# Latent-attention block on one core: the query stage and its border rebuilt, with half-row query passes paired on separate row halves

## The chip, the cores and the metric

One core of a Trainium2 chip. The time is device microseconds of one execution, the median of 3 runs. The engines are named as in the profile: PE (TensorE matmul) with PEld (its weight loads), DVE (VectorE), ACT (ScalarE), POOL (GpSimd), SP (SyncE, which here only issues DMAs).

## What is computed

The kernel is a block of three layers over x (64 batches of 32 tokens, 512 wide) and a context (64 batches of 257 rows, 512 wide): cross-attention of x to the context through latent projections, causal self-attention over the 32 tokens, and a quantised feed-forward layer. The change touches the cross-attention's query side and a few places around it:

```
kv_c = kv @ W_kvc
q_c = q @ W_dq
q_nope = (q_c @ W_uq).reshape(b, lq, H, HD).transpose(0, 2, 1, 3)
q_rope = (q_c @ W_qr).reshape(b, lq, H, R).transpose(0, 2, 1, 3)
k_nope = (kv_c @ W_uk).reshape(b, lk, H, HD)
v = (kv_c @ W_uv).reshape(b, lk, H, HD)
k_rope = kv_c @ W_kr
q_rope = _rope(q_rope, lq)
...
scores = (jnp.einsum('bhqd,bkhd->bhqk', q_nope, k_nope) + jnp.einsum('bhqr,bkr->bhqk', q_rope, k_rope)) * scale
...
out = jnp.einsum('bhqk,bkhd->bqhd', attn, v).reshape(b, lq, H * HD)
return out @ W_o
```

Here H = 16 heads, HD = 128, the query latent q_c is 192 wide, the key latent kv_c 128, and the rotary part R = 64. q is the layer-normed x.

## The kernel before

The 2048 tokens are 16 tiles of 128 (four batches each); four tiles are a chunk of 512 tokens. Each engine runs its own written-out list of work, in program order, and semaphores tie the lists together. The program has four blocks, one after another: `query_stage`, `key_stage`, self-attention and `feed_forward`. A block begins when every engine has ended the one before.

The query stage has two parts. **The front part** runs over the 16 tiles: DVE takes mean and variance and norms the tile (`norm_stats`, `norm_var`, `norm_tile`), POOL computes 1/sqrt, PE turns the tile (`turn`), ACT copies it out, and PE computes the latent queries (`latent`, with W_dq as the stationary side in two halves of columns, the second padded). ACT rounds the latent to the high part `qh` and DVE puts the rest into the low part `ql`. Beside that, one head's product W_uv W_o per tile goes into `wvo` (`value_product`). Then come the products W_uq W_uk per head (`product`, 8 items of 4 heads), which give the stationary weights `wn0` (the first 128 latent rows, high and low) and `wn1` (the last 64 rows, high and low stacked), and the raw weights W_qr, W_kvc and W_kr are rounded and split. Loads stand in SP's list, some behind the counts of finished products.

**The main loop** runs over 4 chunks of 4 tiles. For each tile PE makes two rotary banks of 512 columns with five passes each (`rotary_queries`, tokens as the stationary side), then four heads for the whole chunk with five passes each (`plain_queries`), then turns the rotated rotary queries (`rotary_turn`, 8 transposes). The fifth pass of a bank (L597, L608) multiplies only the last 64 latent rows of the low part, the other rows of `ql` being zero. DVE rotates (`rope`), POOL adds the two rotated halves, ACT copies banks into `qn_st` and `qr_st`, and SP stores these to `qn_d` and `qr_d` in DRAM. The block ends behind all stores.

The key stage then runs over 64 batches; it loads a batch's queries and context, splits the context into high and low parts in `cxs` (`context_high` on ACT, `context_low` on POOL), computes latent keys, scores, and values. For the first batch this is done at the start of the block. The feed-forward block ends with `turn_h` and `down` of tile 15, which nothing overlaps.

## Time and profile before

| | |
|---|---|
| median of 3 runs | 1341.43 us (1340.7 to 1343.11) |
| the profiled execution | 1343.84 us, span 1342.1 us |
| PE busy | 1274.8 us, 95% |
| DVE, ACT, POOL busy | 918.4, 825.1, 762.9 us |
| front part, main loop, border | 73.0, 123.4, 12.0 us |

### The profile page before, as it was taken

What the parts mean: (1) busy time and instruction counts of PE and PEld (TensorE: products, weight loads), DVE (VectorE), ACT (ScalarE), POOL (GpSimd) and SP (SyncE); (2) the same over time, 40 slices, a digit from 0 to 9 for tenths busy, and PEclk for the clock granted to TensorE, in tenths of its full rate; (3) what the DMA queues carried; (4) which work ended last, traced back from release to release, by engine and by line L of the source; (5) the groups of instructions that cost most, each with busy time, mean ns of one, the idle gap of its engine ahead of it and who ended that gap; (6) DMA issues with size and microseconds to landing.
All of it is one profiled execution on the core that took longest, in us unless ns stands there. A gap on an engine that the chain in (4) does not pass through costs nothing. (4 is left out here: it accounts for less than half of the span.)

```text
span 1342.1 us, 25869 instructions
## 1 busy us (share of the span) xinstructions
PE 1274.8 (95%) x8368; PEld 1038.8 (77%) x8386; DVE 918.4 (68%) x2542; ACT 825.1 (61%) x1684; POOL 762.9 (57%) x593
## 2 busy tenths in 40 slices
PE   7989995899999999999999999979999998899998
PEld 6778884799999999999999999757878776444444
DVE  6543332766666666666666666569999998788884
ACT  3434444877777777777777777334545455566665
POOL 1123335987787787787787787224545555344442
PEclk9989996999999999999999999989999999999999
DMA  7624445444344344344344343451111110000000
GB/s 240 219 84 201 204 188 191 150 142 144 122 148 143 120 148 143 120 148 143 120 148 143 120 150 113 157 205 48 48 49 68 47 48 1 8 24 23 23 16 32
DMA packets 95768, 153.90 MB, mean 115 GB/s; under 512 B 9184, under 2 KB 67424, under 8 KB 93664
## 3 DMA queue, kind: packets, MB, share of 16 engines
q1 hardware_dynamic: 95712, 153.18, 34.3%
q8 instruction: 32, 0.52, 0.2%
q14 instruction: 24, 0.20, 0.1%
HBM read 119.60 MB, written 33.55 MB: 114 GB/s over the span
## 5 line engine op out<-in xcount | busy, mean ns | idle before, releaser
L1100 PE MATMUL ps<-wvo,yt 128*128 128x512 f32 x768 | 209.4, 410 | 1.6 <-DVE yt L845 1.6
L776 POOL TENSOR_TENSOR stage<-stage,rinv 128x1024 f32<-128x1024 f32 x64 | 121.2, 1894 | 122.2 <-ACT stage L953 114.7
L1100 PEld LDWEIGHTS ps<-wvo,yt 128*128 128x128 f32 x768 | 144.2, 188 | 34.5 <-DVE yt L845 2.0
L945 ACT ACTIVATE stage<-stage,nb 128x257 f32<-128x257 f32 x256 | 128.1, 503 | 54.8 <-DVE nb L859 54.8
L1547 PE MATMUL s_ps<-self_wqkv,s_xnt 128*128 128x512 f32 x576 | 144.1, 404 | 3.1 <-ACT s_xnt L1461 1.8
L759 POOL TENSOR_TENSOR cxs<-cx,cxs 128x1028 fp32r<-128x1028 f32 x64 | 140.6, 2197 | 0.9 <-ACT cxs L933 0.8
L1547 PEld LDWEIGHTS s_ps<-self_wqkv,s_xnt 128*128 128x128 f32 x576 | 107.5, 191 | 30.1 <-ACT self_wqkv L1518 1.8
L1054 PE MATMUL ps<-kvt,qn 128*128 128x256 f32 x768 | 128.9, 290 | 0.0
L836 DVE TENSOR_TENSOR pt<-ps,pt 128x512 fp32r<-128x512 f32 x128 | 88.3, 691 | 54.9 <-ACT pt L972 53.0
L1031 PE MATMUL ps<-cxs,wkvc 128*128 128x258 f32 x768 | 104.7, 286 | 12.0 <-POOL cxs L759 12.0
L859 DVE CUSTOM_DVE_ANT_0 stage<-ps,stage 128x256 f32<-128x256 f32 x256 | 109.8, 481 | 8.6 <-issue 8.6
L1695 POOL TENSOR_TENSOR f_hq<-f_h,negmagic 128x2048 bf16<-128x2048 f32 x15 | 54.0, 3599 | 96.9 <-ACT f_h L1796 96.9
L1031 PEld LDWEIGHTS ps<-cxs,wkvc 128*128 128x128 f32 x768 | 98.8, 193 | 12.3 <-POOL cxs L759 12.3
L1054 PEld LDWEIGHTS ps<-kvt,qn 128*128 128x128 f32 x768 | 105.4, 191 | 0.0
L366 POOL TENSOR_TENSOR ln_buf<-ln_buf 128x512 f32<-128x512 f32 x32 | 41.3, 1291 | 108.7 <-DVE ln_buf L454 108.7
L1091 PE MATMUL ps<-pt,kvr 128*128 128x512 f32 x384 | 99.9, 395 | 0.3 <-ACT pt L972 0.2
L770 POOL TENSOR_TENSOR qn<-stage,qn 128x512 fp32r<-128x512 f32 x64 | 83.0, 1297 | 5.2 <-ACT qn L938 0.2
L972 ACT CAST pt<-ps 128x512 fp32r<-128x512 f32 x128 | 75.4, 590 | 17.1 <-PE ps L1078 16.8
L958 ACT CAST kvr<-ps 128x512 fp32r<-128x512 f32 x64 | 37.6, 588 | 76.2 <-PE ps L1049 76.2
L827 DVE SCALAR_TENSOR_TENSOR kp<-ps,tk 128x256 f32<-128x256 f32 x64 | 31.2, 488 | 77.7 <-PE ps L1041 77.7
L772 POOL TENSOR_TENSOR qrt<-stage,qrt 64x512 fp32r<-64x512 f32 x64 | 82.4, 1288 | 0.4 <-ACT qrt L940 0.4
L515 ACT COPY stage<-ps_q 128x512 f32<-128x512 f32 x64 | 37.7, 588 | 71.4 <-PE ps_q L608 71.4
(216 smaller groups left out, 3258.9 us busy)
## 6 DMA issues: line engine op xcount, KB each, us to landing
cx<-in_ctxT SPq DMA_DIRECT2D x64, 514.0 KB, 4.3
qn_d<-stage SPq DMA_DIRECT2D x8, 2048.0 KB, 6.3
stage<-qn_d SPq DMA_DIRECT2D x128, 128.0 KB, 2.3
stage<-qr_d SPq DMA_DIRECT2D x128, 128.0 KB, 2.8
stage<-in_Wffn SPq DMA_DIRECT2D x64, 192.0 KB, 2.9
stage<-in_Wffn SPq DMA_DIRECT2D x16, 768.0 KB, 4.7
qr_d<-ln_buf SPq DMA_DIRECT2D x16, 512.0 KB, 4.7
ln_buf<-in_x SPq DMA_DIRECT2D x16, 256.0 KB, 4.1
```

The lines of the kernel that those rows point to most:

```text
L759: pool.tensor_tensor(cxs[:, u, 1, :, 0:LK], cx[:, u, :].rearrange("p (c n) -> p c n", c=DC), cxs[:, u, 0, :, 0:LK].bitcast(F32), ALU.subtr ...
L770: pool.tensor_tensor(qn[:, u, 1, :], qn_l[:, u, :], qn[:, u, 0, :].bitcast(F32), ALU.subtract).then_inc(qnl_s, 1)
L772: pool.tensor_tensor(qrt[0:R, u, :], qr_l[0:R, u, :], qrt[0:R, u, :].bitcast(F32), ALU.subtract).then_inc(qrl_s, 1)
L776: pool.tensor_tensor(pr[:, u, :, 0:LM], pr[:, u, :, 0:LM], rinv[:, u, :].rearrange("p (a b) -> p a b", b=1).to_broadcast([P, 4, LM]), ALU. ...
L836: last = dve.tensor_tensor(pt[:, 1, k, :], (PT0, PT1)[k], pt[:, 0, k, :].bitcast(F32), ALU.subtract)
L859: last = dve.tensor_tensor_reduce(pr[:, u, g, 0:LM], S[:, g, :], mask[:, u, :], -XSCALE, pr[:, u, g, LM:LK], ALU.add, ALU.min, nb[:, u, g: ...
L945: last = act.activation(pr[:, u, g, :], pr[:, u, g, :], ACT.Exp, bias=nb[:, u, g:g + 1], scale=-1.0, accum_out=rsum[:, u, g:g + 1])
L1031: last = pe.matmul(KV[:, 0:LK + 1], wkvc[:, a, c, :], cxs[:, u, b, c, :], start=(i + c == 0), stop=(i == 2 and c == DC - 1))
L1054: pe.matmul(S[:, g, :], qn[:, u, a, g * P:(g + 1) * P], kvt[:, b, 0:LM], start=(i == 0), stop=False)
L1091: last = pe.matmul(OB, kvr[:, r, a, k, :], pt[:, b, k, :], start=(i == 0), stop=(i == 5))
L1100: last = pe.matmul(CB, yt[:, ty, b, k, :], wvo[:, a, head(k), :], start=(k + i == 0), stop=(k == H - 1 and i == 2))
L1547: last = pe.matmul(bank, xnt[:, a, c, :], wqkv[:, b, i, c, :], start=(k + c == 0), stop=(k + c == 2 + DC - 1))
```

## The change

Front part: the tokens are centred by POOL, not scaled; 1/sqrt is applied by ACT as it copies the latent out of its bank (`latent_copy`). The latent product has the turned tokens as its stationary side and all 192 columns of W_dq as the moving side, and two transposes bring it back (`latent_turn`). ACT and DVE write its rows 128 to 191 twice, on both row halves. The raw weights W_qr, W_kvc and W_kr are loaded and split during the tiles; value products begin at tile 6; the last five alternate with the first weight products; six banks in place of four serve the weight products. `wn1` and `wqr1` hold the high part on rows 0 to 63 for one head (or bank) of a pair and on rows 64 to 127 for the other.

Main loop: the rotary weights are the stationary side, so a bank holds two heads by 512 tokens and needs no turning. The fifth pass of each bank takes 64 rows only, `HIGH_ROWS[k % 2]`, and the fifth passes of four heads and of two rotary banks are issued together at a group's end. The rotation works across partitions with tables that were turned once at the start.

Border: the context of batch 0 is split during the last chunk; the query stage's end waits for all stores but the last chunk's second halves, and those are waited for inside the key stage, whose buffers in `stage` were moved out of their way. `qh` and `cxs` share one area. Feed-forward: 24 and 6 transposes of the identity stand ahead of `turn_h` and `down` of the last tile.

```diff
+def idle_turns(pe, bank, ident, count):
+    for i in range(count):
+        pe.transpose(bank[:, (i % 4) * P:(i % 4 + 1) * P], ident, ident)
...
-                sp.wait_ge(k_in, 64)
+                sp.wait_ge(k_in, 48)
                 for u in range(2):
-                    sp.wait_ge(qn_out[u], 16 * CH)
-                    sp.wait_ge(qr_out[u], 16 * TILES // 2)
+                    sp.wait_ge(qn_out[u], 16 * (CH - u))
+                    sp.wait_ge(qr_out[u], 64 * (CH - u))
...
+                    pool.tensor_tensor(xn[:, t % 2, :], xt_in[:, i, :], mv[:, i, 0:1].to_broadcast([P, D]), ALU.subtract).then_inc(xn_s, 1)
...
+                        if isinstance(c, int) and c == CH - 1 and j == 4:
+                            pool.tensor_copy(cxs[:, 0, :, :, LK:LK + 1], ident[:, 0:2 * DC].rearrange("p (a c n) -> p a c n", a=2, n=1))
+                            pool.wait_ge(cxh_s, 1)
+                            pool.tensor_tensor(cxs[:, 0, 1, :, 0:LK], cx[:, 0, :].rearrange("p (c n) -> p c n", c=DC),
+                                               cxs[:, 0, 0, :, 0:LK].bitcast(F32), ALU.subtract).then_inc(cxl_s, 1)
...
+                        dve.tensor_tensor(rc[:, u, :].rearrange("p (b q) -> p b q", q=LQ), bank, tab(0, slice(0, P)), ALU.mult)
+                        dve.tensor_tensor(rs_[low, u, :].rearrange("p (b q) -> p b q", q=LQ), bank[high], tab(1, high), ALU.mult)
+                        dve.tensor_tensor(rs_[high, u, :].rearrange("p (b q) -> p b q", q=LQ), bank[low], tab(1, low),
...
+                def latent_copy(t):
+                    u = t % 2
+                    act.wait_ge(qc_s, t + 1)
+                    after(act, qt_s, t - 1)
+                    act.wait_ge(rstd_s, t + 1)
+                    scale = rstd[:, t % 4:t % 4 + 1]
+                    act.activation(qct[:, u, 0:QC], ps[:, 6 + u, 0:QC], ACT.Identity, scale=scale)
+                    act.activation(qct[:, u, QC:2 * P], ps[:, 6 + u, P:QC], ACT.Identity, scale=scale).then_inc(qcc_s, 1)
...
+                    for c in range(DC):
+                        last = pe.matmul(ps[:, 6 + u, 0:QC], xnt[:, u, c, :], wdq[:, c, :], start=(c == 0), stop=(c == DC - 1))
...
+                for k in range(5):
+                    value_product(11 + k)
+                    if k == 0:
+                        pe.wait_ge(wuqk_in, 32)
+                    product(k)
+                for i in range(5, len(items)):
                     product(i)
...
+                def plain_tail(c, k):
+                    rows = HIGH_ROWS[k % 2]
+                    pe.matmul(ps[:, k % NBANK, :], wn1[rows, head(k), :], ql[rows, c, 1, :], start=False,
+                              stop=True).then_inc(qn_done, 1)
+
+                for c in range(CH):
                     for i in range(4):
-                        t = 4 * c + i
-                        rotary_queries(t)
+                        for j in range(2 * i, 2 * i + 2):
+                            rotary_queries(c, j)
                         for k in range(4 * i, 4 * i + 4):
                             plain_queries(c, k)
-                        rotary_turn(t)
-                for c in range(CH):
-                    chunk(c)
...
+                        for k in range(4 * i, 4 * i + 4):
+                            plain_tail(c, k)
+                        for j in range(2 * i, 2 * i + 2):
+                            rotary_tail(c, j)
...
                 load(0)
+                for u in range(2):
+                    sp.wait_ge(qn_out[u], 16 * (TILES // 4))
+                    sp.wait_ge(qr_out[u], 64 * (TILES // 4))
                 load(1)
...
-                context_high(0, 16, 0)
                 queries_high(0, 16, 0)
...
                 pair(PAIRS - 1)
+                idle_turns(pe, XT, identb, 24)
                 turn_h(TILES - 1)
+                idle_turns(pe, XT, identb, 6)
                 down(TILES - 1)
```

Where instructions stand, at three places. First PE, in the main loop, from the last head of a tile into the next tile, in the kernel before (`ps_q` is the PSUM area, `wn` the head weights, `wqr` the rotary weights):

```order
L604 MATMUL ps_q<-qh,wn 128x512
L605 MATMUL ps_q<-ql,wn 128x512
L606 MATMUL ps_q<-qh,wn 128x512
L607 MATMUL ps_q<-qh,wn 128x512
L608 MATMUL ps_q<-ql,wn 128x512
L615 MATMUL ps_q<-ident,ln_buf 128x128 x8
L593 MATMUL ps_q<-wqr,qh 128x512
```

The same place in the changed kernel (`queries_or_context` is the area that holds `qh`):

```order
L708 MATMUL ps_q<-queries_or_context,wn 128x512
L709 MATMUL ps_q<-ql,wn 128x512
L710 MATMUL ps_q<-queries_or_context,wn 128x512
L711 MATMUL ps_q<-queries_or_context,wn 128x512
L715 MATMUL ps_q<-ql,wn 128x512 x4
L701 MATMUL ps_q<-ql,wqr 128x512 x2
L694 MATMUL ps_q<-queries_or_context,wqr 128x512
```

The eight transposes are gone, and the low-row passes of six banks stand together, four L715 and two L701.

Second PE, from the last latent product to the weight products (L550 and L552 the latent product, L544 the value product, L574 the weight products), before:

```order
L550 MATMUL ps_q<-ln_buf,cx 128x128 x4
L552 MATMUL ps_q<-ln_buf,cx 128x128 x4
L544 MATMUL ps_q<-stage,wuv_st 128x512 x2
L574 MATMUL ps_q<-stage 128x128 x16
L574 MATMUL ps_q<-stage 64x128 x16
```

and in the changed kernel (L635 turns the latent, L625 is the latent product, L644 the value product, L674 the weight products):

```order
L635 MATMUL ps_q<-ident,cx 128x128 x2
L625 MATMUL ps_q<-cx,ln_buf 128x192 x4
L644 MATMUL ps_q<-stage,wuv_st 128x512
L635 MATMUL ps_q<-ident,cx 128x128 x2
L644 MATMUL ps_q<-stage,wuv_st 128x512
L674 MATMUL ps_q<-stage 128x128 x4
L644 MATMUL ps_q<-stage,wuv_st 128x512
L674 MATMUL ps_q<-stage 128x128 x4
```

Value products that stood ahead of all weight products now stand between them.

Third POOL, in the changed kernel, at the end of the last chunk and over the border, with the semaphores waited for:

```order
L403 CAST queries_or_context<-ident 128x8 [waits qr_stored1,qr_read]
L405 TENSOR_TENSOR queries_or_context<-cx,queries_or_context 128x4x257 [waits context_high]
L407 TENSOR_TENSOR ln_buf<-wuv_st 128x16x32
L407 TENSOR_TENSOR ln_buf<-wuv_st 128x16x32 [waits qr_read] x3
L319 UNCONDITIONAL_BRANCH
```

The split of the first context (L405) now stands ahead of the last four rotary additions (L407) and ahead of the border, where it stood behind it.

## Rows read from the trace of the kernel before

**Rows 1.** The page: span and busy time of each engine.

```profile
span 1342.1 us, 25869 instructions
PE 1274.8 (95%) x8368; PEld 1038.8 (77%) x8386; DVE 918.4 (68%) x2542; ACT 825.1 (61%) x1684; POOL 762.9 (57%) x593
```

**Rows 2.** Windows: length; busy PE, PEld, DVE, ACT, POOL; clock, DMA share, GB/s.

```profile
6.20:79.20 73.00, 62.88 (x417) 52.87 (x417) 46.32 (x133) 30.55 (x60) 9.07 (x18) 0.95 0.57 195
79.20:202.60 123.40, 123.35 (x608) 103.31 (x608) 43.33 (x96) 52.81 (x95) 41.31 (x32) 1.00 0.44 183
202.60:214.60 12.00, 0.02 (x1) 0.03 (x1) 0.45 (x3) 2.34 (x4) 2.55 (x4) 0.68 0.66 257
```

**Rows 3.** Timeline, front part: start, duration, engine, line, operation.

```profile
4.92 0.56 POOL L357 TENSOR_TENSOR rstd<-veps,power 128x1 f32<-128x1 f32 x1 [3.40 <-DVE veps L382]
...
9.63 1.91 PE L550 MATMUL ps_q<-ln_buf,cx 128*128 128x128 f32 x8
...
19.55 0.60 PE L536 MATMUL ps_q<-ident,ln_buf 128*128 128x128 f32 x4
...
19.98 1.06 PE L550 MATMUL ps_q<-ln_buf,cx 128*128 128x128 f32 x8
...
21.77 1.02 PE L544 MATMUL ps_q<-stage,wuv_st 128*128 128x512 f32 x2
...
55.70 1.02 PE L544 MATMUL ps_q<-stage,wuv_st 128*128 128x512 f32 x2
```

**Rows 4.** Timeline, TensorE, weight products and the first query matmul.

```profile
62.72 3.81 PE L574 MATMUL ps_q<-stage 128*128 128x128 f32 x32 [1.45 <-issue]
...
71.08 6.68 PE L574 MATMUL ps_q<-stage 128*64 128x128 f32 x32 [4.55 <-DVE wn L439]
...
79.19 0.47 PE L593 MATMUL ps_q<-wqr,qh 128*128 128x512 f32 x1 [1.43 <-issue]
```

**Rows 5.** DMA issues to 230 us: count, KB each, median us to landing.

```profile
stage<-in_WukT SPq DMA_DIRECT2D x1, 1024.0 KB, 5.1
```

**Rows 6.** Timeline, TensorE, main loop: first and last of one tile's twenty.

```profile
81.58 0.39 PE L604 MATMUL ps_q<-qh,wn 128*128 128x512 f32 x1
...
85.89 0.39 PE L608 MATMUL ps_q<-ql,wn 128*128 128x512 f32 x1
```

**Rows 7.** Lines by form, whole span: the score matmuls of self-attention, 32 rows.

```profile
L1578 PE MATMUL s_ps<-s_kt,s_qt 32*128 32x128 f32 x512 | 19.7, 292 | 0.3 <-issue 0.3
```

**Rows 8.** Lines to 420 us: add, copy and rotation of a query bank.

```profile
L366 POOL TENSOR_TENSOR ln_buf<-ln_buf 128x512 f32<-128x512 f32 x32 | 41.3, 1291 | 108.7 <-DVE ln_buf L454 108.7
L515 ACT COPY stage<-ps_q 128x512 f32<-128x512 f32 x64 | 37.7, 588 | 71.4 <-PE ps_q L608 71.4
...
L451 DVE TENSOR_TENSOR ln_buf<-ps_q,tq 128x512 f32<-128x512 f32 x32 | 22.1, 692 | 77.9 <-PE ps_q L597 53.2 <-POOL ln_buf L366 24.7
```

**Rows 9.** Timeline at the border between the query and key stages.

```profile
203.47 0.33 SPq L339 DMA_DIRECT2D qr_d<-ln_buf  x1
...
214.58 2.95 PE L1031 MATMUL ps<-cxs,wkvc 128*128 128x258 f32 x12 [12.02 <-POOL cxs L759]
...
223.13 0.55 PE L1065 MATMUL ps<-krot,qrt 128*128 128x256 f32 x1 [1.01 <-DVE krot_lo L832]
```

**Rows 10.** Waits of SP's queue, 200 to 215 us.

```profile
SPq L345 <- DMA qn_d<-stage: 5.7, 1, 5.7
```

**Rows 11.** Timeline of the last tile's down product and what precedes it.

```profile
1326.64 3.62 PE L1824 MATMUL f_y<-wt,f_hqt 128*128 128x512 bf16 x15
...
1331.70 0.45 PEld L1815 LDWEIGHTS f_ht<-stage,f_hq 128*128 128x128 bf16 x8 [1.94 <-DVE f_hq L1764]
1331.70 1.39 PE L1815 MATMUL f_ht<-stage,f_hq 128*128 128x128 bf16 x16 [1.45 <-DVE f_hq L1764]
...
1333.43 5.23 PE L1824 MATMUL f_y<-wt,f_hqt 128*128 128x512 bf16 x16 [0.34 <-ACT f_hqt L1774]
```

**Rows 12.** Windows at the end.

```profile
1333.10:1336.70 3.60, 3.27 (x8) 1.19 (x9) 0.00 (x0) 1.19 (x2) 0.00 (x0) 0.53 0.00 0
```

More of the change, by code:

```diff
@@ new lines, in _ @@
+                for t in range(TILES):
+                    if t < TILES - 2:
+                        norm_stats(t + 2)
+                        norm_var(t + 2)
+                    if t >= 3:
+                        latent_low(t - 3)
+                    if 5 <= t < 9:
+                        raw_low(t - 5)
+                    if t >= VL + 2:
+                        value_low(t - VL - 2)
+                for t in range(TILES - 3, TILES):
+                    latent_low(t)
+                    value_low(t - 5)
@@ L499, in product_high @@
                     elif what == "qn1":
[L500 to L503 removed]
+                        for k in range(2):
+                            last = act.copy(wn1[HIGH_ROWS[k], 4 * g + 2 * k:4 * g + 2 * k + 2, :].rearrange("p h c -> p (h c)"),
+                                            src[0:QC1, 256 * k:256 * k + 256])
@@ new lines, in chunk @@
+                    for k in range(16):
+                        act.wait_ge(qn_done, 16 * c + k + 1)
+                        if isinstance(c, int) and c == CH - 1 and k == 4:
+                            act.wait_ge(cx_in[0], 16)
+                            act.copy(cxs[:, 0, 0, :, 0:LK], cx[:, 0, :].rearrange("p (c n) -> p c n", c=DC)).then_inc(cxh_s, 1)
+                        if k % 8 == 0:
+                            after(act, qn_out[k // 8], 16 * c)
+                        act.copy(qn_st[:, k // 8, :, k % 8, :],
+                                 ps[:, k % NBANK, :].rearrange("p (b q) -> p b q", b=16)).then_inc(qn_cp, 1)
@@ L523, in _ @@
                 chunk(0)
-                with act.Fori(1, CH) as c:
+                with act.Fori(1, CH - 1) as c:
                     chunk(c)
+                chunk(CH - 1)
             @block.tensor
@@ L537, in turn, with latent, latent_turn @@
                     last.then_inc(xt_s, 1)
+                def latent(t):
+                    u = t % 2
+                    pe.wait_ge(xtc_s, t + 1)
+                    after(pe, qcc_s, t - 1)
+                    for c in range(DC):
+                        last = pe.matmul(ps[:, 6 + u, 0:QC], xnt[:, u, c, :], wdq[:, c, :], start=(c == 0), stop=(c == DC - 1))
+                    last.then_inc(qc_s, 1)
+                def latent_turn(t):
+                    u = t % 2
+                    pe.wait_ge(qcc_s, t + 1)
+                    if t == 0:
+                        pe.wait_ge(set_s, 6)
+                    after(pe, ql_s, t - 1)
+                    for k in range(2):
+                        last = pe.transpose(ps[:, 2 + u, k * P:(k + 1) * P], qct[:, u, k * P:(k + 1) * P], ident[:])
+                    last.then_inc(qt_s, 1)
                 def value_product(h):
@@ L991, in pair @@
                             exps(n - 1, 1 - u)
+                        if isinstance(p, int) and n == 3:
+                            for i in range(2):
+                                act.wait_ge(qr_out[i], 64 * (TILES // 4))
                         if three:
```

445 lines of the change are left out of this document (231 added, 214 removed).

## Prediction

> **What bounds the kernel now.** I read the page first, then windows cut by stage, then the timeline of TensorE inside each stage that the change touches. TensorE is busy for 1274.8 of 1342.1 us [rows 1], so what counts is how much work TensorE is given and where it stands still. The change leaves the inner loops of the key stage, self-attention and the feed-forward part as they are, so I need four places: the front part up to the first query matmul (6.2 to 79.2 us), the main loop of the query stage (79.2 to 202.6 us), the border after it (to 214.6 us), and the last tile.
>
> In the front part TensorE is busy for 62.9 of 73.0 us [rows 2]. Once it runs evenly, a tile takes (55.70 - 21.77) / 11 = 3.08 us: 0.43 us for turning it (19.55 to 19.98), 1.79 us for 16 passes of the latent product (19.98 to 21.77, or 0.112 us for a pass of 128 columns), and the rest, 0.86 us, for two passes of 512 columns of one value product, 0.43 us each [rows 3]. The rate of the plain f32 passes goes with their columns. Then the weight products wait: 1.45 us ahead of the first half, 4.55 us ahead of the second, 1.43 us before the first query matmul; and the second half takes 6.68 us where the first took 3.81 for as many passes [rows 4].
>
> In the main loop 608 instructions fill 123.35 of 123.4 us at full clock [rows 2]: nothing else limits it. From the first to the last of the twenty head passes of a tile there are 19 steps in 85.89 - 81.58 = 4.31 us, so a pass of 512 columns takes 0.227 us [rows 6]. A tile is 123.4 / 16 = 7.71 us; 30 passes make 6.81, and the 8 transposes the other 0.9.
>
> In the border TensorE does nothing for 12.0 us [rows 2, 9], because the stage ends only when all stores have landed: SP waits 5.7 us for the head queries alone [rows 10].
>
> **Front part.** The latent product now has the tokens as its stationary side and 192 columns: 4 matmuls of two passes, 8 x 192/128 x 0.112 = 1.34 us, plus 2 transposes, half of the 0.43 us of four. A tile is 0.43 + 0.22 + 1.34 = 1.99 us without a value product and 2.85 with one, against 3.08. Value products begin only at tile 6. The first tiles are slow as before, since they wait for data and the clock is low: eight latent passes take 1.91 us at 9.63 us [rows 3]. GpSimd can centre tile 0 where it now starts its power operation, at 4.92 us [rows 3]; 1.3 + 0.6 + 1.3 us later tile 1 is centred, at about 8.2. Four turns and two table transposes at the low clock (1.6 us) and eight passes of 192 columns at 1.5 x 0.24 us, with the clock rising on the way (2.6 us), put tile 2 at 12.4 us. Up to tile 5, the scaled copy on ScalarE comes between a latent product and its transpose; I allow 0.3 us of idle, so tile 6 begins at 12.4 + 4 x 2.29 = 21.6 us. Ten tiles of 2.85 us end at 50.1 us. Then the tenth value product releases the load of W_uk, which takes 5.1 us to land [rows 5]: 55.3 us with its issue. Behind it stand eight weight products of 8 passes (0.91 us each by the pass above) and four value products (0.86 us): 10.7 us, to 66.0. The raw weights are rounded and split during the tiles now, so the 4.55 us wait is gone. The 1.4 us from the last product to the first query matmul stay, since the same copy and subtraction lie there. The main loop begins at 67.4 instead of 79.2 us: **11.8 us gained**. TensorE has only about 2 us of idle ahead of W_uk; should the clock fall there, products cost up to 6.68 - 3.81 = 2.9 us more [rows 4]. Bounds: 6 (clock falls, loads are late, first tiles slower) to 15.
>
> GpSimd now centres each tile. The nearest row is its 1.29 us addition of 128x512 [rows 8]; with its small power operation it stays under 2.3 us a tile, so it is hidden. If it were not, each 0.1 us a tile would cost 1.6 us.
>
> **Main loop.** The 128 rotary transposes go, since the rotary queries come out transposed already. There are 16 groups, each with 24 full passes (5.45 us) and 6 half-row passes that alternate between rows 0 to 63 and 64 to 127 and write to different banks. No 64-row pair is in the trace; the nearest row is the 32-row score matmuls of self-attention: 512 passes of 128 columns in 19.7 us, 0.0385 us each, against 0.112 for a full one [rows 7]. So passes on different rows do overlap here. Perfect overlap by four would be 0.028; the excess, 0.0105 x 32 = 0.34 us for each block of 32, I take for entering and leaving the mode, once in each group here. Six tails then cost 3 x 0.227 + 0.34 = 1.02 us (lower bound 0.68, no switching cost; upper bound 6 x 0.227 + 0.34 = 1.70, no overlap). I take 1.02, as it is the same kind of work. A group is 6.47 us, sixteen 103.5, and **19.9 us are gained** (9 to 25).
>
> Does another engine take over at 6.47 us? VectorE has two banks of three operations; its 128x512 one takes 0.69 us [rows 8] and steps start 0.6 us apart, so 3.6 to 4.2 us. GpSimd has 2 x 1.29, ScalarE 4 x 0.59 = 2.4 us. The four head banks are freed one after another during the next eight rotary passes (1.8 us), just in time. The inserted context split (a 2.2 us GpSimd operation in the last chunk) lies in that slack.
>
> **Border.** After the last tail, VectorE rotates two banks (3.7 us), GpSimd adds the last (1.3), SP issues four stores (0.33 us each at the row's price [rows 9], double that with their short pieces), and about 1 us goes to the change of stage. The key stage starts some 8.0 us after TensorE's last pass, and its first matmul can start at once, since its context is ready: 3.9 us sooner than now. But the queries now land behind 3 MB of stores still on their way, the ScalarE work ahead of the shifted keys is in series, and the first rotary scores come no earlier than 18 to 19 us after the loop, where they now come 20.6 us after it (202.55 to 223.13 [rows 9]). **2.0 us gained** (0 to 3.9). Next late is the query DMA, where it was the context split.
>
> **Last tile.** The down product takes 5.23 us where the one before took 3.62; the clock was 0.53 meanwhile [rows 11, 12]. The 24 idle transposes, at the 0.45 / 8 = 0.056 us of the eight loads of the turn, take 1.35 us and fit before 1331.70, and 6 more fit into the 0.34 us gap. If they hold the clock, **1.6 us are gained** (0 to 1.6). The low stretch came after TensorE was idle for 1.45 us and then did transposes alone [rows 11]. The Trainium skill, "TensorE: Matmul & The Clock Gate", Part 4, says that transposes do not count as busy the way matmuls do; by it this term would be zero. No row separates the two, as that stretch also had the idle time. I keep 1.6 and make the other a rival.
>
> **Sum.** 11.8 + 19.9 + 2.0 + 1.6 = 35.3 us. The profiled execution took 1343.84 us (span 1342.1 [rows 1] and 1.7 around it), so it would take 1308.5; the median of the runs is 2.4 us below the profiled one, 1341.43, so I predict 1306.1 us.
>
> **Rivals.** (1) The half-row pairs run one after the other: 48 more passes of 0.227 us, +10.9, 1317.0. For it: two passes with 512 columns each also need two weight loads, which the trace shows only for 32 rows. Against it: rows 7. (2) The front part gives less, 6 instead of 11.8 us, because the clock falls ahead of W_uk or loads are late: 1311.9. (3) It gives more and the border its full 3.9 us: about 1300. (4) Slower: half-row passes do not overlap with anything. A pass is 0.39 us from start to end [rows 6] and a weight load 103.31 / 608 = 0.17 [rows 2]; 96 x 0.56 = 53.8 us instead of the 10.9 that I count for them, +42.9, 1349.0. It decides from 0.51 us a tail. The 0.0385 us of rows 7 speak strongly against it. (5) The transposes do not hold the clock: 1307.7, inside the first case's range. That the change does not do what it says is (1).
>
> **Chances.** Forecast 0.55 (its own range 1301 to 1311, within which rival 5 has 0.45), rival 1 0.20, rival 2 0.12, rival 3 0.10, rival 4 0.03. Leaving out some at either side gives 1299 to 1317. A measurement of this kernel can tell about 0.2%, 2.7 us, from no change. Faster by more: 0.96; within: 0.01; slower by more: 0.03.
>
> **What would show it.** In the profile after: the first query matmul near 67 us; W_uk's wait of about 2 us in place of 4.55; 480 passes in about 103.5 us, with pairs of tails starting almost together; the first key matmul about 8 us after the loop, the first rotary scores 18 to 19 us after it; the clock full in the last down product, 3.6 us long. I am wrong if tails start 0.227 us apart, or if TensorE waits for rotations or copies in the loop.

## The result, and the profile after

The changed kernel took 1318.87 us (median of 4 runs, 1317.35 to 1320.76) where the kernel before took 1341.8 beside it (4 runs). The ratio is 0.9829, 95% interval 0.9812 to 0.9846: 1.7% less time, clear of the noise. The forecast was 1306.1 us with a range to 1317, so the time lies 1.9 us above the range. A repeat gave 1318.56.

The page of the changed kernel, span and busy time, which answers to [rows 1]:

```profile
span 1315.5 us, 25288 instructions
PE 1250.8 (95%) x8175; PEld 1006.5 (77%) x8194; DVE 935.6 (71%) x2520; ACT 810.6 (62%) x1691; POOL 779.8 (59%) x609
```

Windows of the changed kernel, cut where its own stages end, with the columns of [rows 2]: front part, main loop, border up to the first key matmul.

```profile
6.20:71.80 65.60, 57.26 (x322) 45.19 (x321) 43.19 (x111) 39.00 (x99) 25.08 (x34) 1.00 0.62 213
71.80:178.12 106.32, 106.32 (x480) 78.56 (x480) 62.05 (x90) 32.24 (x62) 40.62 (x32) 1.00 0.63 207
178.12:188.68 10.56, 0.00 (x0) 0.03 (x1) 4.14 (x6) 1.62 (x4) 2.97 (x4) 0.68 0.75 262
```

Three lengths are to be held against those of [rows 2]: the front part ends at 71.80 instead of 79.20, the loop lasts 106.32 instead of 123.4, the border 10.56 instead of 12.0. Stage by stage, forecast and measured:

| stage | forecast gain | measured gain |
|---|---|---|
| front part (first query matmul) | 11.8 | 79.19 - 71.80 = 7.4 |
| main loop | 19.9 | 123.4 - 106.32 = 17.1 |
| border (first rotary scores after the loop) | 2.0 | 20.6 - 20.9 = -0.3 |
| last tile | 1.6 | 1.6 |

That is 25.8 us of the 26.6 by which the two spans differ. The medians differ by 22.9 only, since the profiled execution of before lay 2.0 us above the median of the four runs beside the changed kernel (2.4 above that of the three runs that the prediction had) and that of after 1.5 us below its own.

**Front part.** TensorE's timeline in the changed kernel (L625 latent product, L635 turn of the latent, L644 value product):

```profile
26.98 1.02 PE L644 MATMUL ps_q<-stage,wuv_st 128*128 128x512 f32 x2
...
29.05 0.41 PE L635 MATMUL ps_q<-ident,cx 128*128 128x128 f32 x2 [0.61 <-DVE ql L432]
29.30 1.47 PE L625 MATMUL ps_q<-cx,ln_buf 128*128 128x192 f32 x8
33.37 1.10 PE L644 MATMUL ps_q<-stage,wuv_st 128*128 128x512 f32 x2 [2.60 <-DVE wvo L454]
...
36.26 1.02 PE L644 MATMUL ps_q<-stage,wuv_st 128*128 128x512 f32 x2
```

From 33.37 to 36.26 an undisturbed tile takes 2.89 us, close to the 2.85 forecast. The value product at 33.37 itself stood 2.60 us for the low part (L454) of the product two before it, whose bank it needs. VectorE in the same stretch:

```profile
27.39 0.68 DVE L418 BATCH_NORM_STATS2 stats<-ln_buf 128x6 f32<-128x512 f32 x1
...
28.82 1.42 DVE L446 TENSOR_TENSOR wkvc<-stage,wkvc 128x512 fp32r<-128x512 f32 x1
30.17 0.68 DVE L418 BATCH_NORM_STATS2 stats<-ln_buf 128x6 f32<-128x512 f32 x1
...
31.60 1.02 DVE L449 TENSOR_TENSOR wkr<-stage,wkr 128x128 fp32r<-128x128 f32 x1
32.54 0.68 DVE L454 TENSOR_TENSOR wvo<-ps_q,wvo 128x512 fp32r<-128x512 f32 x1
```

and GpSimd:

```profile
28.66 1.04 POOL L390 TENSOR_TENSOR ln_buf<-ln_buf,mv 128x512 f32<-128x512 f32 x1 [1.89 <-DVE veps L426]
29.66 1.00 POOL L392 TENSOR_TENSOR rstd<-veps,power 128x1 f32<-128x1 f32 x1
31.43 1.04 POOL L390 TENSOR_TENSOR ln_buf<-ln_buf,mv 128x512 f32<-128x512 f32 x1 [0.78 <-DVE veps L426]
```

VectorE hardly rests from 27.39 to 33.1: it is behind, and the value product's low part is last in each tile's list, behind statistics and a raw split. Two things put it behind: late x tiles (six waits of L418 for in_x, 8.5 us in all, the longest, 4.1, ending at 13.68) and the four raw splits, which took 6.6 us. How much each cost is argued here; the experiments part them in part.

**Main loop.** A tail is the fifth pass of a bank, on 64 rows. One change to the half-row mode and back, TensorE, changed kernel (L711 last full pass, L715 head tails, L701 rotary tails, L694 first pass of the next group):

```profile
77.19 0.40 PE L711 MATMUL ps_q<-queries_or_context,wn 128*128 128x512 f32 x1
77.52 0.73 PE L715 MATMUL ps_q<-ql,wn 64*128 64x512 f32 x4
78.08 0.40 PE L701 MATMUL ps_q<-ql,wqr 64*128 64x512 f32 x2
78.41 0.50 PE L694 MATMUL ps_q<-queries_or_context,wqr 128*128 128x512 f32 x1
78.75 0.39 PE L695 MATMUL ps_q<-ql,wqr 128*128 128x512 f32 x1
```

From the start of the first tail (77.52) to that of the next full pass (78.41) are 0.89 us, where six full passes would take 1.39. A group is 106.32 / 16 = 6.64 us (the L694 that begins a group starts at 78.41, 85.04, 91.68 us and so on). The full passes, though, stand 0.231 us apart and not 0.227.

**Border.** SP and TensorE, changed kernel (L369 the last four rotary stores, L812 the first query load, L1134 the first key matmul, L1168 the first rotary scores; before in [rows 9]):

```profile
183.99 3.89 SPq L369 DMA_DIRECT2D qr_d<-ln_buf  x4
188.65 1.85 SPq L812 DMA_DIRECT2D stage<-qn_d  x2
```

```profile
188.68 2.92 PE L1134 MATMUL ps<-queries_or_context,wkvc 128*128 128x258 f32 x12 [10.56 <-PEq L319]
...
199.05 0.55 PE L1168 MATMUL ps<-krot,qrt 128*128 128x256 f32 x1 [1.02 <-DVE krot_lo L933]
```

**Last tile.** TensorE, then the window of the last down product (L1927; before in [rows 11, 12]):

```profile
1305.17 1.50 PE L165 MATMUL f_xt<-stage 128*128 128x128 bf16 x24
1306.78 1.38 PE L1918 MATMUL f_ht<-stage,f_hq 128*128 128x128 bf16 x16
1307.99 0.50 PE L165 MATMUL f_xt<-stage 128*128 128x128 bf16 x6
1308.73 3.40 PE L1927 MATMUL f_y<-wt,f_hqt 128*128 128x512 bf16 x15 [0.24 <-ACT f_hqt L1877]
```

```profile
1308.70:1312.10 3.40, 3.37 (x15) 1.36 (x14) 0.00 (x0) 0.66 (x1) 0.00 (x0) 1.00 0.00 0
```

The granted clock is 1.00 where it was 0.53. One of the sixteen passes of L1927 is missing from this trace; in the repeat below all sixteen are there and take 3.63 us, against 5.23 before.

### The profile page after: what moved, and what is told of

It is laid out like the page before. It is cut to its first block and busy times, and to the rows that moved or that the text cites. A ratio compares the mean times of both kernels' runs of the same rounds, so it can differ in the third digit from the quotient of the medians.

```text
span 1315.5 us, 25288 instructions
## 1 busy us (share of the span) xinstructions
PE 1250.8 (95%) x8175; PEld 1006.5 (77%) x8194; DVE 935.6 (71%) x2520; ACT 810.6 (62%) x1691; POOL 779.8 (59%) x609
## 5 line engine op out<-in xcount | busy, mean ns | idle before, releaser
L861 POOL TENSOR_TENSOR queries_or_context<-cx,queries_or_context 128x1028 fp32r<-128x1028 f32 x63 | 138.1, 2193 | 0.1
L1134 PE MATMUL ps<-queries_or_context,wkvc 128*128 128x258 f32 x768 | 104.3, 286 | 10.6 <-PEq L319 10.6
L1134 PEld LDWEIGHTS ps<-queries_or_context,wkvc 128*128 128x128 f32 x768 | 98.4, 192 | 11.0 <-issue 11.0
L1157 PEld LDWEIGHTS ps<-kvt,qn 128*128 128x128 f32 x768 | 104.8, 190 | 1.0 <-POOL qn L872 1.0
L407 POOL TENSOR_TENSOR ln_buf<-wuv_st 128x512 f32<-128x512 f32 x32 | 41.2, 1290 | 88.2 <-DVE wuv_st L508 88.2
L1194 PEld LDWEIGHTS ps<-pt,kvr 128*128 128x128 f32 x384 | 67.5, 188 | 12.6 <-DVE pt L937 0.8
```

What stands on the lines that cost most here:

```text
L861: pool.tensor_tensor(cxs[:, u, 1, :, 0:LK], cx[:, u, :].rearrange("p (c n) -> p c n", c=DC), cxs[:, u, 0, :, 0:LK].bitcast(F32), ALU.subtr ...
L1134: last = pe.matmul(KV[:, 0:LK + 1], wkvc[:, a, c, :], cxs[:, u, b, c, :], start=(i + c == 0), stop=(i == 2 and c == DC - 1))
L1157: pe.matmul(S[:, g, :], qn[:, u, a, g * P:(g + 1) * P], kvt[:, b, 0:LM], start=(i == 0), stop=False)
L1194: last = pe.matmul(OB, kvr[:, r, a, k, :], pt[:, b, k, :], start=(i == 0), stop=(i == 5))
```

## The experiments

Theory: the front part lost 4.4 us to VectorE being late (raw splits, late x tiles); the loop's pairs overlap, and 2.8 us are missing there through a dearer change of mode and slower full passes; the border is held by the stores' issue. Rivals: pairs that do not overlap, and a front part held by the fullness of the DMA queues. Ratios are to the kernel before, run beside each.

**Repeat.** No edit; the measure for what follows.

> The changed kernel once more, for a second profile and more runs beside which the others are read. If the spread of its four runs (1317.4 to 1320.8 us) is chance, the median lies at 1317 to 1320 us, and stage by stage the profile agrees with the first within 0.3 us. If the changed kernel has a stage whose length varies from run to run, the profile shows which: by that theory one stage differs by 1 us or more.

1318.56 us (5 runs, 1317.42 to 1319.54), ratio 0.9827 [0.9813, 0.984]; loop 106.32 us again, first query matmul at 71.96. That end of the front part hides a difference. TensorE's value products around the long wait, in the repeat:

```profile
31.98 1.10 PE L644 MATMUL ps_q<-stage,wuv_st 128*128 128x512 f32 x2 [2.49 <-DVE wvo L454]
...
36.41 1.16 PE L644 MATMUL ps_q<-stage,wuv_st 128*128 128x512 f32 x2
```

The tile behind the wait takes 4.43 us here and 2.89 in the first profile (33.37 to 36.26), because the granted clock fell behind the wait here (0.50 from 34 to 36 us) and stayed at 1.00 there. Eight profiles have a front part with these same lists of work. In five (the first, and those with the pairing undone, the single store, the lighter rotation and the swap alone) the clock stayed up and the first query matmul came at 70.58 to 71.80 us; in three (this one, the tails apart and the one without the idle transposes) it fell and the matmul came at 71.96 to 73.28. So a first query matmul inside 70.6 to 73.3 us tells nothing of an edit. The kernel before, run beside each, had medians from 1341.1 to 1342.7 us, so a difference of 1 us between two medians below is not counted on.

**Pairing undone.**

```diff
-                    pe.matmul(ps[:, k % NBANK, :], wn1[rows, head(k), :], ql[rows, c, 1, :], start=False,
+                    pe.matmul(ps[:, k % NBANK, :], wn1[:, head(k), :], ql[:, c, 1, :], start=False,
```

(and the same in the rotary tail).

> The fifth pass of each bank goes over all 128 rows instead of 64 (it adds the product of the two low parts, which the reference does not tell from rounding); nothing else moves, so that no two passes can run side by side. If the pairs really run side by side, 96 passes of 0.231 us replace the 1.10 us a group that six tails cost in the changed kernel's profile: a group goes from 6.64 to 6.93 us and the time rises by 4.7 us. If the pairs gain nothing (rival 1), the time stays within 1 us.

1323.48 us, ratio 0.9862 [0.9844, 0.9879], 4.9 us more than the repeat. The loop is 181.84 - 70.87 = 110.97 us, 6.94 a group. So the pairs do run together, and pairing is worth 4.7 us; the other 12.4 of the loop's 17.1 us are there without it and come from the transposes' going. The passes of this kernel are 0.231 us apart too: that does not come from the half-row mode.

**Each tail behind its own bank.**

```diff
                             rotary_queries(c, j)
+                            rotary_tail(c, j)
...
                             plain_queries(c, k)
-                        for k in range(4 * i, 4 * i + 4):
                             plain_tail(c, k)
-                        for j in range(2 * i, 2 * i + 2):
-                            rotary_tail(c, j)
```

> Each half-row pass stands directly behind the four full passes of its bank, so each is entered and left by itself. If entering and leaving the half-row mode costs 0.1 us each time, as the starts in the profile say (0.33 us from the last full pass to the first tail, 0.34 us from the first full pass after, where 0.231 is normal), a group is 30 x 0.231 + 6 x 0.21 = 8.2 us, and the time rises by about 25 us. If the switch costs nothing, a group is 6.93 us, +4.7 us.

1361.9 us, ratio 1.0153 [1.0137, 1.0168]: slower than before, and 43.3 us over the repeat where 25 were expected. The loop is 221.78 - 73.00 = 148.78 us, 9.30 a group instead of the 8.2 expected. TensorE over one bank (L715 and L701 the tails):

```profile
76.08 0.50 PE L708 MATMUL ps_q<-queries_or_context,wn 128*128 128x512 f32 x1
...
76.88 0.40 PE L711 MATMUL ps_q<-queries_or_context,wn 128*128 128x512 f32 x1
77.21 0.49 PE L715 MATMUL ps_q<-ql,wn 64*128 64x512 f32 x1
77.63 0.51 PE L708 MATMUL ps_q<-queries_or_context,wn 128*128 128x512 f32 x1
77.97 0.39 PE L709 MATMUL ps_q<-ql,wn 128*128 128x512 f32 x1
```

A bank is 77.63 - 76.08 = 1.55 us, of which four full passes are 0.92; a lone tail costs 0.62. From the last full pass it is 0.33 us to the tail (0.10 over a full pass), 0.42 to the next full pass (0.19 over), 0.34 to the one behind (0.11 over): 0.39 us for a visit to the half-row mode. The expectation had counted 0.21 of it. The grouped kernel pays as much once a group: 6.64 - 24 x 0.231 - 3 x 0.231 = 0.40. So halving the rows pays only with grouping: 6.94 us a group with full rows, 6.64 with the halves together, 9.30 with the halves apart.

**Without the idle transposes.**

```diff
-                idle_turns(pe, XT, identb, 24)
                 turn_h(TILES - 1)
-                idle_turns(pe, XT, identb, 6)
```

> The 24 and the 6 idle transposes at the end are left out. If they hold the clock (the term of 1.6 us), the last down product takes 5.2 us again and the end is 1.6 us longer. If the clock stayed up only because the end of the program now falls at another moment, the down product stays at 3.4 us and nothing changes.

1321.06 us, ratio 0.9845 [0.9832, 0.9858], 2.5 us over the repeat; its timeline and window, and behind them the same product in the repeat:

```profile
1308.45 1.38 PE L1918 MATMUL f_ht<-stage,f_hq 128*128 128x128 bf16 x16 [1.45 <-DVE f_hq L1867]
1310.17 5.21 PE L1927 MATMUL f_y<-wt,f_hqt 128*128 128x512 bf16 x16 [0.35 <-ACT f_hqt L1877]
```

```profile
1310.00:1313.50 3.50, 3.33 (x9) 1.19 (x10) 0.00 (x0) 1.03 (x2) 0.00 (x0) 0.51 0.00 0
```

```profile
1309.80 3.63 PE L1927 MATMUL f_y<-wt,f_hqt 128*128 128x512 bf16 x16
```

The wait of 1.45 us and the clock of 0.51 are back, and the product takes 5.21 instead of 3.63 us: 1.6 of the 2.5 us. The two intervals overlap, and the rest is no more than the front part varies by. Transposes alone, from 1305.17 to the down product at 1308.73, held the clock at 1.00. The Trainium skill, "TensorE: Matmul & The Clock Gate", Part 4, has it that transposes do not count as busy the same way; as a rule for keeping a full clock the measurement decides against that here. Whether transposes alone would raise a low clock no run shows.

**Wo's loads paced out.**

```diff
-                    if t < 14:
-                        h = 2 * (t - 6)
+                    for h in {6: (0, 2), 8: (4,), 9: (6,), 11: (8,), 12: (10,), 13: (12,), 14: (14,)}.get(t, ()):
```

> The loads of W_o go out at the pace at which they are used (tiles 6, 8, 9, 11, 12, 13, 14) instead of one with each tile from 6 to 13. In the changed kernel VectorE waits 12.0 us in seven waits for token tiles, with value_low queued behind the statistics, and TensorE then stands idle for 2.6 us at 33 us and for shorter times beside it. If the token tiles are late because they share the DMA engines with W_o, these waits shrink and the first query matmul comes 3 to 4 us sooner (71.8 to 68 us), and the time falls by as much. If the tiles are late for their own sake (issue behind the centring of earlier tiles), nothing moves.

1319.32 us, ratio 0.9838 [0.9825, 0.9851]: no gain. L454 was again waited for 2.6 us, and the clock fell behind that wait (the tile behind it took 4.57 us), so the first query matmul came at 73.23. The loads ahead of the tenth x tile were the same as in the changed kernel, so this did not test the fullness of the queues well.

**VectorE's order.**

```diff
                 for t in range(TILES):
+                    if t >= 3:
+                        latent_low(t - 3)
+                    if t >= VL + 2:
+                        value_low(t - VL - 2)
                     if t < TILES - 2:
                         norm_stats(t + 2)
```

> VectorE's list in the front part is reordered: latent_low and value_low stand ahead of the statistics of tile t+2, and the raw-weight splits behind them. If TensorE's idle time at 33 us comes from value_low being queued behind a wait for a token tile, it goes and the first query matmul comes 2 to 4 us sooner. If the token tile itself is what TensorE lacks, the idle time only moves to the turn of the tile and the time stays within 1 us.

1316.86 us, ratio 0.9821 [0.9808, 0.9835], 1.7 us under the repeat (0.8 by the ratios), which the two intervals do not part. The first query matmul came at 71.10, not the 2 to 4 us sooner that were expected. TensorE around the wait:

```profile
30.99 1.87 PE L644 MATMUL ps_q<-stage,wuv_st 128*128 128x512 f32 x2 [1.99 <-DVE wvo L454]
...
35.57 1.02 PE L644 MATMUL ps_q<-stage,wuv_st 128*128 128x512 f32 x2
```

The long wait shrank from 2.6 to 2.0 us, but the clock fell behind it, to 0.50 from 32 to 34 us, and the tile took 4.58 us instead of 2.89. That fall hides 1.7 us of what the order may have given.

**One store of 128 partitions at the border.** The rotary queries stand in memory by partition; one store a half instead of four, and four loads of 32 partitions a batch instead of two.

```diff
-                        for i in range(4):
-                            a, w = i // 2, i % 2
-                            sp.dma_start(qr_d[HR * a:HR * a + HR, w, bass.ds(16 * c, 16), 128 * g:128 * g + 128],
-                                         qr_st[HR * i:HR * i + HR, g].rearrange("p b j q -> p b (j q)")).then_inc(qr_out[g], 16)
+                        sp.dma_start(qr_d[:, bass.ds(16 * c, 16), 128 * g:128 * g + 128],
+                                     qr_st[:, g].rearrange("p b j q -> p b (j q)")).then_inc(qr_out[g], 16)
```

> The rotary queries are stored in the order of their partitions, with one DMA of 128 partitions in place of four of 32; the key stage reads each batch with four loads of 32 partitions in place of two of 64. In the changed kernel the last four stores hold SP for 3.89 us ahead of the border. If that issue time sets the start of the key stage, it starts 3 to 3.5 us sooner after the loop (10.6 to about 7.5 us) and the time falls by 2 to 3 us. If the block's start hangs on the DMAs that are on their way, the gap stays at 10.6 us. Two more load issues for each batch should be hidden in the key stage; if not, the time rises instead.

1317.36 us, ratio 0.9826 [0.9812, 0.9839]: by the whole time hardly a difference from the repeat (0.9827), where 2 to 3 us less were expected. SP and TensorE of this kernel at the border:

```profile
183.78 0.38 SPq L367 DMA_DIRECT2D qr_d<-ln_buf  x1
```

```profile
184.94 2.92 PE L1133 MATMUL ps<-queries_or_context,wkvc 128*128 128x258 f32 x12 [6.92 <-PEq L319]
...
193.30 1.65 PE L1156 MATMUL ps<-kvt,qn 128*128 128x256 f32 x6 [3.15 <-POOL qn L871]
...
197.72 0.55 PE L1167 MATMUL ps<-krot,qrt 128*128 128x256 f32 x1 [1.02 <-DVE krot_lo L932]
```

The issue falls from 3.89 to 0.38 us and the key stage starts 3.6 us earlier, but 3.15 us are then waited for the queries (L1156): their two loads hold SP for 3.44 us where they held it for 1.85, and ScalarE has the queries only 1.0 us sooner after the loop (13.3 instead of 14.3). The first rotary scores come 19.7 us after the loop instead of 20.9: of 3.6 us, 1.2 are kept.

**A lighter rotation.** VectorE's two sine products of 64x512 become one of 128x64; the kernel leaves out most of the sine part, so its output is not the reference's.

> The rotation leaves out most of the sine part (the two operations of 64x512 become one of 128x64; the output is not the reference's), so VectorE is idle for most of the loop. A full pass starts every 0.231 us in the changed kernel and every 0.227 us in the kernel before. If VectorE's reading of PSUM or its writing slows TensorE, passes go back to 0.227 us. If not, they stay at 0.231 us. After the loop, the rotation's tail shrinks by 2.2 us or more, and the border with it.

One run, 1318.97 us. Passes are still 0.231 us apart, the loop is 106.3: VectorE's load does not slow them. The rotation's tail shrank by 2.2 us (the stores start 3.7 us after the loop instead of 5.9), but the four stores then took 5.17 us instead of 3.89, and the border is only 0.9 us shorter, 9.67: against the expectation, most of the tail's gain was lost in SP's queue.

**Raw splits spread.**

```diff
-                    if 5 <= t < 9:
-                        raw_low(t - 5)
+                    if t in (5, 7, 9, 11):
+                        raw_low((t - 5) // 2)
```

> The changed kernel with the splits of the raw weights (copies of ScalarE, subtractions of VectorE) spread over the turns of tiles 4 to 11, one in every second tile instead of one in each of tiles 4 to 8; the load of Wo's heads 10 and 11, which waited for all four, waits for the first, heads 12 and 13 for two, heads 14 and 15 for four. The order of VectorE within a tile is as in the changed kernel. Theory A, that the 6.6 us of those subtractions, packed into tiles 5 to 8, set VectorE back and with it the first value products: the longest wait of L644 for the weight product's low part falls from 2.6 to under 1 us, the first query matmul comes at 68 to 70 us instead of 71.8, and the time is 2 to 3 us under that of the changed kernel. Rival B, that the late x tiles alone do it (the DMA queues are full until 27 us): the waits stay, the first query matmul comes at 71 to 72, and the time is within 1 us of the changed kernel's.

1320.11 us, ratio 0.9845 [0.9826, 0.9864]: no gain, and the first query matmul at 71.06. The first stall is nearly gone, but the timelines of TensorE, VectorE and SP show a new one:

```profile
30.05 1.10 PE L644 MATMUL ps_q<-stage,wuv_st 128*128 128x512 f32 x2 [0.42 <-DVE wvo L454]
...
43.92 1.10 PE L644 MATMUL ps_q<-stage,wuv_st 128*128 128x512 f32 x2 [2.37 <-DVE wvo L454]
```

```profile
31.26 0.68 DVE L446 TENSOR_TENSOR wkvc<-stage,wkvc 128x512 fp32r<-128x512 f32 x1
...
37.22 0.28 DVE L449 TENSOR_TENSOR wkr<-stage,wkr 128x128 fp32r<-128x128 f32 x1
...
41.65 0.69 DVE L418 BATCH_NORM_STATS2 stats<-ln_buf 128x6 f32<-128x512 f32 x1 [3.39 <-DMA ln_buf<-in_x]
```

```profile
28.27 0.43 SPq L324 DMA_DIRECT2D ln_buf<-in_x  x1
37.53 0.33 SPq L327 DMA_DIRECT2D stage<-in_Wo  x1
37.90 0.91 SPq L324 DMA_DIRECT2D ln_buf<-in_x  x2
```

SP issued nothing from 28.7 to 37.53: its Wo load waited for the last raw split, and two x loads stood behind it. VectorE then waited 3.39 us for the tile. In the changed kernel the same wait ends at 32.65, soon enough for all but 1.59 us; the later splits moved it to where it costs more.

**The Wo load behind the last x tile.**

```diff
-                            sp.wait_ge(wql_s, {10: 1, 12: 2, 14: 4}[h])
+                            sp.wait_ge(wql_s, {10: 1, 12: 2}[h])
                         load_out(h)
+                sp.wait_ge(wql_s, 4)
+                load_out(14)
```

> The spread raw splits, and the load of Wo's heads 14 and 15, which waits for the last of them, moved behind the load of the last x tile. In the run with the spread alone the first stall of L644 had shrunk from 2.6 to 0.42 us, but a new one of 2.37 us stood at 43.9, where the x tile came late because SP stood from 28.7 to 37.5 us in the wait for the last split with that x load behind it. Theory A, that those two are the whole loss of the front beside the latent's low part: no wait of L644 before 50 us is over 0.6 us, the first query matmul comes at 68.5 to 69.3, and the time is 2 to 3 us under the changed kernel's 1318.6. Rival B, that the x tiles are late for the fullness of the DMA queues: a wait of over 1.5 us stays, and the first query matmul comes at 70.5 or later.

1315.38 us (5 runs, 1314.34 to 1316.45), ratio 0.9803 [0.9789, 0.9816]: 3.2 us under the repeat. One wait is left before 50 us,

```profile
30.48 1.10 PE L646 MATMUL ps_q<-stage,wuv_st 128*128 128x512 f32 x2 [1.08 <-DVE wvo L456]
```

(more than the 0.6 expected), and the first query matmul comes at 68.92, outside the 70.6 to 73.3 of the unchanged front part. Against the 71.80 of the first profile 2.9 of the 4.4 us are back. So theory A holds in the main, though its limit on the waits was missed: the order of the lists, not the fullness of the queues, cost most of the front's loss.

**The three together, and with the moved load.**

> The spread of the raw splits, VectorE's list with the latent's and the value product's low parts ahead of the statistics, and the single rotary store of 128 partitions, together. They touch different places (the front, twice, and the border), so if each keeps its own gain against the changed kernel's repeat of 1318.6 (1.7 us from the order, 1.2 from the store, 1 to 3 from the spread), the time is 1312.5 to 1314.5. If the order and the spread only mend the same stall, 1315 to 1316.

1316.26 us, ratio 0.9807 [0.9792, 0.9823], just above the higher of the two expected ranges; SP's stall cost 1.68 us at 46 us here.

> The spread raw splits with the moved Wo load, the reordered VectorE list and the single rotary store. The three without the moved load gave 1316.3 and still had a 1.68 us wait of L644 at 46 us. If that wait came from the x load behind SP's wait, it goes, the first query matmul comes at 68.5 to 69 instead of 70.5, and the time is 1314 to 1315; if not, 1316.

1314.62 us, ratio 0.9795 [0.9782, 0.9809]. The first query matmul comes at 67.92, with one wait of 0.35 us of L644 during the tiles; the loop is 106.32 us.

**The halves of the latent swapped in their places.**

```diff
-    qh = area[:, 0:2 * TILES * P].rearrange("p (c k n) -> p c k n", c=CH, k=2)
-    ql = sb("ql", [P, CH, 2, 4 * P], F32R)
+    ql = area[:, 0:2 * TILES * P].rearrange("p (c k n) -> p c k n", c=CH, k=2)
+    qh = sb("qh", [P, 2, CH, 4 * P], F32R).rearrange("p k c n -> p c k n")
```

> The changed kernel with the high and the low half of the latent swapped in their places: the high half in a buffer of its own, laid out with its two row blocks outermost as in the kernel before, the low half in the buffer that the context takes later. Theory A, that a full pass of the query stage takes 0.231 us instead of 0.227 because of where the high half lies or how it is laid out: the passes fall to 0.227 and the query stage to about 104.8 us. Rival B, that neither matters: the passes stay at 0.231 and the stage at 106.3.

One run, 1317.56 us; the loop is 176.90 - 71.64 = 105.26 us, between the 104.8 of theory A and the 106.3 of rival B.

> The same with the two halves of the latent swapped in their places, which took the query stage from 106.3 to 105.3 us in the single look at that change alone. If placement is the cause, the query stage is 1.0 to 1.1 us shorter than in the kernel without the swap run beside it, with passes whose moving operand is the buffer of its own 0.227 to 0.228 apart, and the median is 0.5 to 1.5 us lower, which five rounds can hardly tell; if it was chance, both stages agree within 0.2 us.

1312.16 us (5 runs, 1311.68 to 1313.03), ratio 0.9778 [0.9764, 0.9791], the best version, 2.2% under the kernel before. The loop is again 105.26 us. The plain passes of one bank shape, by form, 76 to 170 us, moving operand in the shared buffer (first row) and in the buffer of its own:

```profile
L709 PE MATMUL ps_q<-queries_or_context,wn 128*128 128x512 f32 x58 | 22.9, 395 | 0.0
L708 PE MATMUL ps_q<-qh,wn 128*128 128x512 f32 x58 | 22.6, 389 | 0.0
```

The 1.06 us are the same in both pairs of kernels (106.32 to 105.26). By their starts, passes with the high half as moving operand now stand 0.2267 us apart, those with the low half 0.2333; in the changed kernel both stood 0.231. With these the loop comes out: 16 x (18 x 0.2267 + 9 x 0.2333 + 0.40) = 105.3 us. The swap changed place and layout together, so which of the two does it stays open. The shared area alone is not it, for in the changed kernel the low half had a buffer of its own and its passes stood 0.231 apart too. The median fell by 2.5 us against the kernel without the swap, of which the loop accounts for 1.1; the rest no stage was found for, and the two intervals overlap.

## Why the prediction was wrong

It missed by 1318.87 - 1306.1 = 12.8 us: 4.4 in the front part, 2.8 in the loop, 2.3 at the border, less 0.8 gained elsewhere in the span; the other 4.1 us come from the last step of the sum, from the profiled execution to the median. It took off 2.4 us because the profiled execution of before lay so far above its median, as if that were a property of the kernel; that of the changed kernel lay 1.5 below its own. Without this step's miss the forecast would have been 1310.2, still 8.7 too low.

- **Front part, forecast 11.8, measured 7.4: the step that failed.** The tile of 2.85 us (2.82 to 2.89 undisturbed) and the rate of the weight products came as worked out. The turn of tile 6 came at 21.64 where 21.6 was forecast, but by luck: tile 2 was turned at 11.17 instead of 12.4, and the four tiles from there took 2.46 to 3.07 us each instead of 2.29. Wrong was "Ten tiles of 2.85 us end at 50.1 us": they ended at 54.1, and that is 4.0 of the 4.4 us. I had counted TensorE's work and checked only GpSimd as its supplier. I did not follow VectorE's list, on which the raw splits, the statistics and the low parts stand in one row, nor SP's, on which x loads stand behind a load that waits for the splits. "The raw weights are rounded and split during the tiles now" was costed at nothing without naming its cover, and the cover was not there. With SP's list mended and the splits spread, the first query matmul came at 68.92 us, with VectorE's order too at 67.92, against 67.4 forecast, so the rest of the working of this term holds. Rival 2, late loads and 6 us gained, was nearest in its mechanism; the fall of the clock that it also names came in some executions, behind the 2.5 us wait and not ahead of W_uk, and cost 1.5 to 1.7 us.
- **Main loop, forecast 19.9, measured 17.1: mechanism right, size off.** The pairs overlap (rival 1 falls with the 4.9 us of the unpaired kernel). By the prediction's own terms the transposes were 16 x 0.9 = 14.4 us and the pairs 5.5; measured are 12.4, the slower passes in it, and 4.7. The switching cost, taken as 0.34 us from [rows 7], is 0.40 by the same sum: 1.0 us in sixteen groups. Taking 0.227 us for a full pass from [rows 6] was wrong by 0.004: 27 of them in 16 groups are 1.7 us. The swap got 1.1 of these back, so they hang on the operands' place or layout, which the prediction did not count as a cost.
- **Rival 4**, that tails could cost more than they save, did not come about in the grouped order. Its sum is wrong: it takes off 10.9 us as what the forecast counts for the 96 tails, but the forecast counts 16 x 1.02 = 16.3. So its time was 1343.6 and not 1349.0, and its threshold about 0.57 us a tail and not 0.51. The kernel with each tail alone, 0.62, crosses either, and is slower than before.
- **Border, forecast 2.0, measured -0.3.** The key matmul came 10.56 us after the loop instead of 8.0. The four stores were priced at 0.33 us each, "double that with their short pieces", 1.3 to 2.6 in all; they took 0.97 each, 3.89 in all. The pieces are not what makes them dear, for the single store has the same pieces of 512 bytes and took 0.38. The rotation and the last addition ahead of them took 5.9 us instead of 5.0, as the rotation's steps stood 0.71 us apart and not 0.6. That the queries are next late was right: it is why the single store kept only 1.2 of its 3.6 us.
- **Last tile, forecast 1.6, measured 1.6.** The transposes held the clock, as the kernel without them shows; rival 5 falls. That was a choice between two readings that no row parted, not a deduction.
- **Range.** The bounds for the terms (6 to 15, 9 to 25, 0 to 3.9, 0 to 1.6) held three of the four, and the border's -0.3 lay just below its own. But I added the middle values and let the range end at one rival. Two modest shortfalls at once, 4.4 and 2.8, with that of the border and the 4.1 of the last step, went past it.

## What to carry to other kernels

Where work is moved into a stage that has a little idle time on every engine, write out the list of each supplier for one period, the DMA-issuing queue too, and look for what stands behind an instruction that waits; here two such lists cost more than any rate. Half-row passes paid here when they were grouped so that the mode was entered once for six of them, and lost when it was entered for each. Price a store by a store of its own shape, not by another one's issue time. Compare medians with medians: one profiled execution can lie 2 us to either side. And look at the granted clock behind every wait of TensorE before a stage's length is put down to an edit.

## What the runs showed of the hardware

- **VectorE and GpSimd shut each other out.** The same subtraction from SBUF (L446) took 1.42 us when it began at 28.82 inside GpSimd's 28.66 to 29.70, and 0.68 when it began at 31.26 with GpSimd at rest, in the run with the spread splits; L449 took 1.02 inside GpSimd's operation at 31.43, and 0.28 when alone. From 28.82 to the end of GpSimd's operation at 29.70 are 0.88 us, close to the 0.74 of difference. GpSimd's power operation behind it took 1.00 instead of 0.55 us. The Trainium skill, "SBUF — State Buffer", "Summary: rules for kernel authors", says that a VectorE operation with two SBUF inputs and a GpSimd one that reads SBUF do not share the port: the second waits until the first is done. The rows agree, and I should have counted with it: the splits took 6.6 us in the changed kernel and 4.3 when spread.
- **A visit to the 64-row mode costs 0.39 to 0.40 us** with 512 columns, entering, leaving and the uncovered half together.
- **The issue of a store of 32 partitions** took 0.97 us (four of them 3.89), that of the same data as one store of 128 partitions 0.38, with pieces of 512 bytes in both. The four varied: 5.17 us for them in the run with the lighter rotation.
- **The clock may or may not fall behind the same wait.** Behind the wait of 2.6 us in the front part TensorE's granted clock stayed at 1.00 in the first profile and fell to 0.50 from 34 to 36 us (1.2 instead of 2.4 GHz) in the kernel without the idle transposes, whose front part is the same; the tile behind it took 2.89 and 4.57 us.
- **A full pass stood 0.227, 0.231 or 0.233 us apart** in kernels that differ in where and how the latent's halves lie, at the same granted clock of 1.00. Place and layout were changed together.
